# An attention and expert layer: a dense end, stack copies at another pace, statistics by tile, reciprocals on GpSimd

### What does this kernel compute?

```python
def _L0_attn_ref(x, qkv_w, qkv_b, proj_w, proj_b):
    qkv = x @ qkv_w.T + qkv_b
    ...
    q = q * cos + _rotate_half(q) * sin
    k = k * cos + _rotate_half(k) * sin
    attn = jnp.einsum('abhqd,abhkd->abhqk', q, k) * hd ** (-0.5)
    attn = jax.nn.softmax(attn, axis=-1)
    out = jnp.einsum('abhqk,bhkd->abhqd', attn, v)
    out = jnp.swapaxes(out, 1, 2).reshape(B, N, D)
    return out @ proj_w.T + proj_b

def _L0_ffn_ref(x, gate_w, expert_w):
    scores = jnp.einsum('bsh,eh->bse', x, gate_w)
    onehot = jax.nn.one_hot(jnp.argmax(scores, axis=-1), gate_w.shape[0], dtype=x.dtype)
    expert_out = jnp.einsum('bsh,efh->bsef', x, expert_w)
    return x + jnp.einsum('bsef,bse->bsf', expert_out, onehot)

x = x + _L0_attn_ref(_layernorm(x), qkv_w, qkv_b, proj_w, proj_b)
x = x + _L0_ffn_ref(_layernorm(x), gate_w, expert_w)
```

### What was edited?

In the expert step of the last two quads, the tokens of a quad now go through all eight experts by dense matmuls of 512 columns, and VectorE adds the chosen ones; before, only the last quad did so, and the quad before it went through the masked experts. These matmuls and sums use the three single banks, in two parts of four experts. The store of the last quad but one is issued before that of the last. For batches after the first, the copies that build the stack of queries and keys begin with queries; for batches two and three they start 43 turns earlier, one in two turns. The load of the next batch starts 14 turns earlier and its statistics are taken tile by tile. The reciprocal of the row sums of the first 15 quads goes from VectorE (`reciprocal`) to GpSimd (`tensor_tensor` with `pow` and a constant of -1), at the same turn; that of the last quad stays. At the start, the biases are loaded through ScalarE's queue and permuted first, and the sine table comes after the transposes of the tokens.

```diff
+D_EXPERTS = (L_STAGE + 1, L_PROJ)
+D_SUMS = (L_INVERT, L_Z)
+D_STORE = L_GATES
...
-    turns = {"load": (-90,), "stats": (-72, -70, -68, -66), "root": (-63,), "xn": (-57, -45), "xt": (-51, -39, -5, -3),
-             "qk": (-37, -35, -19, -7, 13, 25, 27, 29), "turned": (-34, -6, 26, 30), "rope": (-31, 1, 33, 43), "split": (-13, 7, 39, 51), "v": (45, 57, 59, 61), "stack": (76,)}
-    early = {("load", 0): 0, ("stats", 0): 4, ("stats", 1): 5, ("stats", 2): 7, ("stats", 3): 8, ("root", 0): 17, ("xn", 0): 18, ("xn", 1): 21,
+    turns = {"load": (-104,), "stats": (-97, -95, -91, -89, -85, -81, -75, -73, -65), "root": (-63,), "xn": (-57, -45), "xt": (-51, -39, -5, -3),
+             "qk": (-37, -35, -19, -7, 13, 25, 27, 29), "turned": (-34, -6, 26, 30), "rope": (-31, 1, 33, 43), "split": (-13, 7, 39, 51), "v": (45, 57, 59, 61), "stack": (33,)}
+    early = {("load", 0): 0, **{("stats", n): (4, 4, 5, 5, 7, 7, 8, 8, 9)[n] for n in range(TPB + 1)}, ("root", 0): 17, ("xn", 0): 18, ("xn", 1): 21,
...
 def score_ring():
 
+    yield "biases",
     yield "weights",
-    for n in range(2):
-        yield "table", n, 0
+    yield "table", 0, 0
     yield "xt", 0, 0
     yield "xt", 0, 1
-    yield "biases",
+    yield "table", 1, 0
     yield "late qk", 1
...
+        if t in D_EXPERTS:
+            for u in range(2):
+                yield "all experts", LAST - 1, D_EXPERTS.index(t), u
         if t == L_GATES:
             yield "gates", LAST
+            for part in range(2):
+                for u in range(2):
+                    yield "all experts", LAST, part, u
...
-        LOAD_ORDER = [(qk, half, j, r) for qk, half in ((1, 0), (0, 0), (0, 1)) for j in range(PAIR) for r in range(len(Q_PARTS))]
-
+        LOAD_ORDER = [(qk, half, j, r) for qk, half in ((0, 0), (1, 0), (0, 1)) for j in range(PAIR) for r in range(len(Q_PARTS))]
 
         EACH = PAIR * len(Q_PARTS)
         EARLY = EACH + EACH // 2
-        FIRST_ORDER = LOAD_ORDER[EACH:2 * EACH] + LOAD_ORDER[:EACH] + LOAD_ORDER[2 * EACH:]
 
         def load_stack(eng, b, n):
-            qk, half, j, r = LOAD_ORDER[n] if b else FIRST_ORDER[n]
...
+            qk, half, j, r = LOAD_ORDER[n]
...
-                g = quad_due(t, Q_STORE, STORE_LATE)
-                if g is not None:
-                    sp.wait_ge(t_y, g + 1)
+                g = LAST - 1 if t == D_STORE else quad_due(t, Q_STORE, LAST - 1)
+                if g is not None:
+                    if g < LAST - 1:
+                        sp.wait_ge(t_y, g + 1)
+                    else:
+                        sp.wait_ge(s_mfree, M_AT["all experts", g, 1, 1] + 1)
                     for i in range(2):
                         sp.dma_start(out_rows(out, g, i), x1[i * BLOCK:(i + 1) * BLOCK, g % 2, :, :]).then_inc(t_out[g % 2], 16)
                 if t == L_STORE:
-                    sp.wait_ge(t_sum, 2 * E)
+                    sp.wait_ge(s_mfree, M_AT["all experts", LAST, 1, 1] + 1)
...
-                        now = [t - turn_of("stack", b)]
+                        every = 2 if b > 1 else 1
+                        now = [(t - turn_of("stack", b)) // every] if (t - turn_of("stack", b)) % every == 0 else []
                     for at in now:
                         if not 0 <= at < LOADS:
                             continue
                             sp.wait_ge(s_hi1, at // EACH)
                             sp.wait_ge(s_mid1, at // EACH)
                             sp.wait_ge(s_lo1, at // EACH)
+                        if b and at == EACH:
+                            sp.wait_ge(s_lo, 4 * b)
                         if b and at == 0:
-                            sp.wait_ge(s_lo, 4 * b)
+                            sp.wait_ge(s_lo, 4 * b - 3)
...
+            nc.gpsimd.memset(mone[:, :], -1.0)
...
+                g = quad_due(t, Q_INVERT)
+                if g is not None:
+                    pool.wait_ge(t_den, 16 * (g + 1))
+                    need(pool, t_rdst, 16 * (g - 1))
+                    nc.gpsimd.tensor_tensor(rden[:, g % 2, :], den[:, g % 2, :], mone[0:QH * GROUPS_C, 0:1].broadcast_to((QH * GROUPS_C, BLOCK)), ALU.pow).then_inc(t_rd, 1)
...
+            def tile_statistics(b, n):
+
+                if n == 0:
+                    dve.wait_ge(s_x, 32 * b)
+                    dve.wait_ge(s_mv, b * TPB)
+                    dve.wait_ge(s_xn, 2 * b)
+                if n < TPB:
+                    nc.vector.bn_stats(bn6[:, n, :], x_sb[:, n, :]).then_inc(s_bn, 1)
+                if n > 0:
+                    dve.wait_ge(s_bn, b * TPB + n)
+                    nc.vector.bn_aggr(mv[:, n - 1, :], bn6[:, n - 1, :]).then_inc(s_mv, 1)
...
+            def choose_experts(g, part):
+
+                par, done = g % 2, 2 * (E - 2) * (g - LAST + 1) + (E - 2) * part
+                over = [filled_with("all experts", g, part, u) for u in range(2)]
+                dve.wait_ge(t_oh, g + 1)
+                dve.wait_ge(t_x1z, g + 1)
+                for n in range(E):
+                    i, u = divmod(n, 2)
+                    e = part * E // 2 + i
+                    if i > 0:
+                        dve.wait_ge(t_sum, done + n - 1)
+                    elif part == 1:
+                        dve.wait_ge(s_mfree, M_AT["all experts", g, 0, u] + 1)
+                    ins = nc.vector.scalar_tensor_tensor(x1[:, par, u, :], over[u][:, i * D:(i + 1) * D], hit[:, par, u, e:e + 1], x1[:, par, u, :], ALU.mult, ALU.add)
+                    if i < E // 2 - 1:
+                        ins.then_inc(t_sum, 1)
+                    else:
+                        ins.then_inc(s_mfree, 1)
...
-                    for n in range(4):
+                    for n in range(TPB + 1):
                         if t == turn_of("stats", b, n):
-                            statistics(b, 2 * n, 2 * n + 2)
-
-                g = LAST if t == L_INVERT else quad_due(t, Q_INVERT)
-                if g is not None:
-                    dve.wait_ge(t_den, 16 * (g + 1))
-                    need(dve, t_rdst, 16 * (g - 1))
-                    nc.vector.reciprocal(rden[:, g % 2, :], den[:, g % 2, :]).then_inc(t_rd, 1)
+                            tile_statistics(b, n)
+
+                if t == L_INVERT:
+                    dve.wait_ge(t_den, 16 * (LAST + 1))
+                    dve.wait_ge(t_rdst, 16 * (LAST - 1))
+                    nc.vector.reciprocal(rden[:, LAST % 2, :], den[:, LAST % 2, :]).then_inc(t_rd, 1)
...
-                    chosen = onehot if g < LAST else hit
+                    chosen = onehot if g < LAST - 1 else hit
...
-                    par = LAST % 2
-                    dve.wait_ge(t_oh, LAST + 1)
-                    dve.wait_ge(t_x1z, LAST + 1)
-                    for n in range(2 * E):
-                        e, u = divmod(n, 2)
-                        at = S_AT["all experts", u]
-                        if e == 0:
-                            dve.wait_ge(s_sfull, at + 1)
-                        need(dve, t_sum, n - 1)
-                        nc.vector.scalar_tensor_tensor(x1[:, par, u, :], ps_s[at % 2][:, e * D:(e + 1) * D], hit[:, par, u, e:e + 1], x1[:, par, u, :], ALU.mult, ALU.add).then_inc(t_sum, 1)
+                    for part in range(2):
+                        choose_experts(LAST, part)
+                if t in D_SUMS:
+                    choose_experts(LAST - 1, D_SUMS.index(t))
...
             pe.wait_ge(s_idp, 1)
             to = fill_s("biases",)
             pe.wait_ge(s_bqk, 16)
             for a in range(2):
                 ins = mm(to[:, 2 * a:2 * a + 2], id_perm[:, a, :], b_cols[:, :], start=True, stop=True)
             ins.then_inc(s_sfull, 1)
+            pe.wait_ge(s_wqkv, 16)
+            to = fill_s("weights")
...
+            table_half(0, 0)
+            tokens_t(0, 0, UT)
+            tokens_t(0, 1, UT)
+            table_half(1, 0)
+            pe.wait_ge(s_sfree, S_AT["xt", 0, 1] + 1)
...
+            def all_experts(g, part):
+                for u in range(2):
+                    mm(fill_m("all experts", g, part, u)[:, :], z_t[:, g % 2, u * P:(u + 1) * P],
+                       ew_t[:, part * E // 2:(part + 1) * E // 2, :].rearrange("p e d -> p (e d)"), start=True, stop=True).then_inc(s_mfull, 1)
...
+                if t == D_EXPERTS[1]:
+                    all_experts(LAST - 1, 1)
...
+                if t == D_EXPERTS[0]:
+                    all_experts(LAST - 1, 0)
                 if t == L_GATES:
-                    for u in range(2):
-                        to = fill_s("all experts", u)
-                        for part in range(2):
-                            ins = mm(to[:, part * HALF:(part + 1) * HALF], z_t[:, LAST % 2, u * P:(u + 1) * P],
-                                     ew_t[:, part * E // 2:(part + 1) * E // 2, :].rearrange("p e d -> p (e d)"), start=True, stop=True)
-                        ins.then_inc(s_sfull, 1)
+                    for part in range(2):
+                        all_experts(LAST, part)
```

(86 more changed lines are left out.)

### Where does the old version spend its time?

How to read it: one execution, slowest core, us unless ns; L and a number is a source line. 1 busy time by engine, 2 the same in 40 slices (tenths; PEclk the granted TensorE clock), 3 DMA queues, 4 the chain that set the end, 5 groups by cost and what they waited for, 6 DMA issues and landing times.

```text
span 810.7 us, 14619 instructions
## 1 busy us (share of the span) xinstructions
PE 766.0 (94%) x4994; PEld 266.8 (33%) x4996; DVE 695.5 (86%) x1322; ACT 598.4 (74%) x809; POOL 388.6 (48%) x531
## 2 busy tenths in 40 slices
PE   6889999999999999989999999989999999999975
PEld 3222232233333333333333333323233333233334
DVE  3788999989999999988999999999999999999203
ACT  2425888777887878777887878777887878888861
POOL 6343485354735764454654861332525242424352
PEclk9865999999999999999999999999999999999997
DMA  4234312442202113442202013443101010101110
GB/s 113 39 45 58 74 32 48 68 93 35 63 1 74 35 39 55 70 86 36 68 1 60 23 32 58 69 82 35 52 1 54 2 50 8 36 22 28 35 41 13
DMA packets 49624, 37.18 MB, mean 46 GB/s; under 512 B 20632, under 2 KB 42912, under 8 KB 49552
## 3 DMA queue, kind: packets, MB, share of 16 engines
q1 hardware_dynamic: 48634, 35.77, 22.3%
q10 hardware_dynamic: 918, 0.49, 0.2%
HBM read 15.16 MB, written 2.40 MB: 22 GB/s over the span
## 4 chain that ended last, share of the span: by engine, by line
PE 81%; DVE 8%; issue 4%; ACT 3%; DMA 2%; POOL 1%; SPq 0%; ACTq 0%; DVEq 0%; POOLq 0%
PE ps_o L1224 27%; PE ps_m L1084 19%; PE ps_s L1100 15%; PE ps_s L1188 8%; DVE mx L966 6%; ACT prob L837 3%; PE ps_s L1162 2%; PE ps_s L1171 1%; PE ps_m L1232 1%; PE ps_s L1004 1%; PE ps_s L996 1%; POOL zm L668 1%; PE ps_m L1033 1%; DMA den<-o_sb 1%; PE ps_s L1178 1%
## 5 line engine op out<-in xcount | busy, mean ns | idle before, releaser
L966 DVE TENSOR_REDUCE mx<-ps_m 128x1 f32<-128x512 f32 x1024 | 636.8, 682 | 47.8 <-PE ps_m L1084 46.9
L837 ACT ACTIVATE prob<-ps_s 128x1024 f32<-128x1024 f32 x512 | 496.3, 1021 | 24.7 <-PE ps_s L1100 17.2
L1224 PE MATMUL ps_o<-prob,v_ring 128*32 128x512 f32 x2048 | 274.5, 608 | 0.1
L1084 PE MATMUL ps_m<-k_st,q_st 48*128 48x512 bf16 x1024 | 229.0, 392 | 16.4 <-DVE mx L966 15.2
L1100 PE MATMUL ps_s<-q_st,k_st 51*128 51x512 bf16 x1024 | 199.8, 386 | 7.2 <-DMA q_st<-ms_t 3.2
L1084 PEld LDWEIGHTS ps_m<-k_st,q_st 48*128 48x128 bf16 x1024 | 70.4, 93 | 291.0 <-DVE mx L966 238.8
L668 POOL TENSOR_TENSOR zm<-z_t,oh_bc 128x1024 f32<-128x1024 f32 x30 | 86.7, 2923 | 18.1 <-PE ps_s L1100 13.7
L823 ACT ACTIVATE e_sb<-ps_s 128x128 f32<-128x128 f32 x120 | 33.3, 277 | 81.8 <-PE ps_s L1188 80.6
L1188 PE MATMUL ps_s<-ew_t,zm 128*128 128x128 f32 x480 | 87.0, 307 | 5.1 <-POOL zm L668 5.1
L676 POOL TENSOR_TENSOR x<-x,e_sb 128x256 f32<-128x256 f32 x45 | 32.7, 727 | 113.6 <-ACT e_sb L823 111.2
L1100 PEld LDWEIGHTS ps_s<-q_st,k_st 51*128 51x128 bf16 x1024 | 50.2, 93 | 84.2 <-ACT prob L837 16.1
(11 more groups left out here) (131 smaller groups left out, 473.2 us busy)
## 6 DMA issues: line engine op xcount, KB each, us to landing
oh_bc<-max_rows SPq DMA_DIRECT2D x15, 512.0 KB, 3.8
q_st<-split_sb SPq DMA_DIRECT2D x96, 64.0 KB
k_st<-split_sb SPq DMA_DIRECT2D x48, 128.0 KB
rc<-rc SPq DMA_DIRECT2D x48, 64.0 KB, 2.0
xres<-in_L_attn_x SPq DMA_DIRECT2D x32, 64.0 KB, 2.4
out<-x SPq DMA_DIRECT2D x31, 64.0 KB, 2.1
a_raw<-o_sb SPq DMA_DIRECT2D x60, 32.0 KB
a_rden<-rden_t SPq DMA_DIRECT2D x15, 128.0 KB
```

Source lines behind the costliest of these rows:

```text
L837: nc.scalar.activation(prob[:, s % SLOTS, :, :].rearrange("p a q -> p (a q)"), src[:, :], ACT.Exp, scale=SCALE).then_inc(s_sfree, 1)
L966: nc.vector.tensor_reduce(mx[:, hq % 2, j, a, tile, half_k:half_k + 1], src[:, :], AX.X, ALU.max).then_inc(s_mfree, 1)
L1084: mm(to[:, :], q_st[rows, par, half, 2 * hg + a, tile * P:(tile + 1) * P], k_st[rows, par, 2 * hg + a, half_k * HALF:(half_k + 1) * HALF], ...
L1224: ins = mm(ps_o[i * CG:(i + 1) * CG, :], v_ring[:, g % 2, tile, i, :], prob[:, (v + i // 2) % SLOTS, i % 2, :], start=tile == 0, stop=tile ...
```

### What were the times without the change?

| what | value |
|---|---|
| median of three runs | 810.83 us (810.57 to 816.68) |
| the profiled execution: time, span | 812.59 us, 810.7 us |
| TensorE matmul busy | 766.0 us, 94% of the span |
| VectorE busy | 695.5 us, 86% |
| ScalarE busy | 598.4 us, 74% |
| GpSimd busy | 388.6 us, 48% |
| TensorE in the chain that ended last | 81% |

### What did the forecast say?

The prediction took TensorE to bound the main loop (94% busy, 81% of the chain). Its terms summed as 811 + 70 - 2 - 5 - 1 = 873 us; it predicted 872 us, range 845 to 893.

### Did it help?

Change in run time: +11.9%.

The kernel with the change takes 910.48 us (median of four runs, 907.1 to 912.13) against 811.75 us before (median of four, 810.57 to 816.68): a ratio of 1.119, with a 95% interval of 1.115 to 1.123. It is 98.7 us slower. The profiled execution has a span of 910.3 us against 810.7 us.

What follows compares the result with a forecast made beforehand.

Steps and rivals of the forecast that it cites:

- The main cause: In the main loop, the power on GpSimd ahead of the split of the maxima delays TensorE: 70 us over fifteen quads.
- the length of the power: On GpSimd, 0.157 us a column and 0.41 us fixed, so an estimated 10.4 us for 64 columns.
- The wait: TensorE stands still before the transposing matmul of the rows: 4.3 us in one quad, 65 us for fifteen, taken as 70.
- a wait costs its own length: In the main loop, TensorE's standstill was priced at 4.3 us a quad, with nothing added for slower work after it.
- The copies: Copies to the stack of queries and keys: their new pace was counted as nothing.
- The gains: Savings set against the wait: 2 us from VectorE, 5 us at the end, 1 us at the start.
- The dense end: At the kernel's end, spread matmul and projection come some 3 us sooner and the last store frees 1.5: 5 us gained.
- the work freed on VectorE: Fifteen reciprocals of 0.53 us leave VectorE, 8 us, of which 2 us were to show.
- the start: At the start of the kernel, a gain of 1 us.
- The rival, a power that is not proportional in its columns: On GpSimd, 64 columns end within 6 us, before the rows are wanted: 803 us; chance 0.15 of over 1% faster.

### Why was the prediction right in its direction and too small?

**The main cause was foreseen.** The measured loss of 98.7 us comes from the power on GpSimd: with the 15 reciprocals put back on VectorE and all else of the change kept, the kernel took 830.5 us in place of 910.5; with the power alone added to the kernel before, it took 915.7 us in place of 812.4. The prediction worked the length of the power out from powers of 2 and 8 columns (726 and 1665 ns) as 10.4 us for 64; it measured 10.55 us. It named the place too: the power stands ahead of the split of the maxima in GpSimd's program, and TensorE's transpose waits for that split.

**The wait was put a little low.** It was worked out as 4.3 us in one quad of the second batch and as 70 us for fifteen. Measured were 4.51 us in the same quad and 79.6 us in all, 5.3 us each. In the kernel before, the masks ended 7.0 us ahead of the transpose in the quad that was read (257.18 and 264.15 us), but only 6.0 us ahead of it in one of the last batch (621.08 and 627.10 us), and the wait of that quad measured 5.88 us after. One quad was taken for all, with 5 us added, and the term was 10 us too small.

**The step that failed was that a wait costs its own length.** The prediction priced the standstill of TensorE and put what comes behind it at nothing, without a reason. In each of the fifteen waits the granted clock fell from 1.00 to 0.50, and some 5 us of the work after it ran at 1.2 GHz. With idle matmuls in front of the wait, which kept the clock at 1.00 and cured nothing else, the kernel took 892.2 us in place of 910.5. These 18.3 us are rather too little for the clock, as the idle matmuls held TensorE up a little themselves; their own 68.4 us left out, its busy time fell by 25.6 us (789.7 to 764.1 us). By these two reckonings the clock cost between 18 and 26 us. This alone would have brought the forecast of 872 us to between 890 and 898, and with the 10 us of the wait to between 900 and 907. The page "TensorE: Matmul & The Clock Gate" of the Trainium skill, section "HAM oscillation — how this bites in real kernels", tells of a kernel whose waits throttle TensorE anew at each tile, with half the throttled time as the price; this trace agrees that each wait throttles it anew, and with about that price for what runs then, 1.93 us against 1.07 us for the same eight passes.

**The copies were put at nothing, without a reason, and cost 21 us by themselves.** Queries first means that the copies of keys, twice as large, fall beside the store of the reciprocals and the DMA of the maxima, in the same queue of SyncE. With the new copies alone the kernel before took 833.2 us against 812.2, with 21.1 us of waits of TensorE for the maxima's DMA; with the old copies put back in the kernel whose reciprocals were all on VectorE it went from 830.5 to 811.7 us. In the change as it was measured most of this is hidden: TensorE waited for that DMA only 4.4 us, once. SyncE's rows of the change show why. The store itself waits for the power, so at the later two places the copies of keys ahead of it were all issued 5.5 us or more before it, and the spread followed the store after 1.8 us, where with the reciprocals on VectorE it took 7.0 us at the same place (here the first of the two):

```profile
338.75 2.03 SPq L351 DMA_DIRECT2D k_st<-split_sb  x3
346.33 0.54 SPq L421 DMA_DIRECT2D rden_t<-rden  x1
346.92 0.61 SPq L351 DMA_DIRECT2D k_st<-split_sb  x1
348.17 0.61 SPq L425 DMA_DIRECT2D a_rden<-rden_t  x1
```

So the two costs do not add: 103.3 us for the power alone and 21.0 us for the copies alone, but 98.7 us for the whole change. The prediction did not ask what the copies would now stand in front of.

**The gains were put too high.** The dense end was to bring 5 us and brought 3.1 us by the trace; the work freed on VectorE was to bring 2 us and the start 1 us. With neither the power nor the new copies, the rest of the change (dense end, start, earlier load, statistics) took 811.7 us against 812.2, no difference that can be measured. VectorE was not freed on the whole: it was busy for 695.3 us after and 695.5 us before, since the 8.1 us of reciprocals that left were made up for by 4.2 us more of expert sums, 3.1 us more of maxima and smaller rows. Nor was it the bound, as it had waited 46.9 us for TensorE's tiles of maxima before; what 8 us less on it would be worth alone, no run shows. With the 8 us of gains left out as well, the forecast of 872 us becomes 908 to 915 us; 910.5 us were measured.

**The rival, a power that is not proportional in its columns,** would have given 803 us. It is ruled out by 10.55 us for 64 columns and 5.44 us for 32. The 803 us was wrong besides: without any loss by the power the change took 830.5 us.

### What carries over to other kernels?

When work goes to an engine that is off the critical path, ask first what stands behind it in that engine's program, when the bound engine wants that, and how long the new instruction is at its real size; its busy share says nothing. With 32 columns, nearly inside the slack, the power cost at most 6 us, and with 64 columns 80 us. The power at full width but behind the split in GpSimd's program was not tried. A standstill of TensorE is to be priced with its clock: here each of 5.3 us cost another 1.2 to 1.7 us (18.3 and 25.6 us by fifteen). And a copy that is moved in a shared queue is to be judged by the small, urgent transfers that come behind it, not by whether anyone waits for the copy.

### What the chip showed that was not expected

The power on GpSimd costs 0.160 us a column, (10.553 - 5.437) / 32, and the tile of 64 partitions has nearly the same price a column as one of 128 (0.157 us, from 726 ns for 2 columns and 1665 ns for 8). At 64 columns it takes 20 times as long as the reciprocal on VectorE. The page "GPSIMD Engine Reference" of the Trainium skill, section "Engine selection", calls GpSimd about 2 times slower than VectorE for an elementwise add, multiply or max of two inputs. For a sum the traces agree (1270 ns against 692 ns for 128 by 512); the factor does not carry over from a sum to a power.

The store of the reciprocals, 16 KB from SBUF, was followed by its dependent transfer after 1.8 to 1.9 us where no copies were issued round it, after 2.8 to 4.1 us with copies of queries of 64 KB (the kernel before; 4.6 us at one place with the old copies back in the change), and after 7.0 to 9.3 us with copies of keys of 128 KB (the kernels with the new copies and all reciprocals on VectorE). In the change itself the first such place, with copies of keys too, had 4.5 us (182.42 and 186.94 us), and at the later ones, where the store came 5.5 us or more behind the copies, the dependent transfer followed after 1.8 us. Why the keys hold it back by more than their size was not tried.

TensorE waited 87.2 us for the split with the power alone and 79.6 us with the whole change. The traces place these 7.6 us in three quads, whose waits were 8.97, 6.97 and 8.95 us with the power alone and 5.39, 4.87 and 5.84 us in the change; the other twelve differ by 1.2 us in all, the other way. In each of the three, with the power alone, GpSimd had first stood idle (13.6, 2.0 and 3.0 us) for the DMA that spreads the choice of experts, so that its masks, the power behind them and the split all came later; in the change it stood idle for it 9.0 us at the first of the three and not at the others. What delays that DMA there was not tried.
